# Layer 0's keys and queries as float32 products straight from X, four steps earlier

## The edit

The 64 columns of the key and query weights get a buffer of their own, WKQ, filled by a DMA that goes first; the input of batch 0 goes second, and the full weights of layer 0 third. The unit of keys and queries of layer 0 is now four float32 matmuls (two halves of 512 positions by two tiles of channels) that read WKQ and X themselves, not the split parts. For batch b+1 the unit, with the two engines' readings of it and the six DMAs behind them, stands in step 1 of batch b where it stood in step 5. The waits for the split input and weights move to the values, and GpSimd's shift of X, which overwrites it, waits for the unit. Layer 1 keeps its order.

```diff
+                WKQ = sb("WKQ", [PART, CT, 2 * K0], F32, stage)
...
-                            if i == 5 and b + 1 < B:
+                            if i == (5 if L1 else 1) and b + 1 < B:
                                 order += [("k", k, b + 1) for k in range(min(2, NQK))]
...
+                            def project_narrow(b):
+                                if b == 0:
+                                    e.wait_ge(wkq_loaded, 16)
+                                e.wait_ge(x_loaded[b], 16)
+                                slot = slot_taken(("k", 0, b))
+                                for h in range(2):
+                                    mv = slice(h * HALF, (h + 1) * HALF)
+                                    mm = split_products(e, psD[0:2 * K0, slot, mv],
+                                                        [(WKQ[:, t, :], X[:, b, t, mv]) for t in range(CT)])
+                                mm.then_inc(unit_full, 1)
...
                             def values(i, b):
                                 slot = slot_taken(("v", i, b))
+                                if not L1 and i == 0:
+                                    if b == 0:
+                                        e.wait_ge(w_low[layer], 1)
+                                    e.wait_ge(xh_done, CT * (b + 1))
+                                    e.wait_ge(xl_done, CT * (b + 1))
...
-                                    if not L1 and i == 5 and more:
+                                    if not L1 and i == 1 and more:
                                         project(0, b + 1)
...
-                                    if more and i == 5:
+                                    if more and i == (5 if L1 else 1):
                                         for k in range(min(2, NQK)):
                                             low(k, b + 1)
...
-                                    if more and i == 5:
+                                    if more and i == (5 if L1 else 1):
                                         for k in range(min(2, NQK)):
                                             high(k, b + 1)
...
                             def shift(b):
+                                e.wait_ge(unit_full, index["k", 0, b] + 1)
...
+                            e.dma_start(WKQ[:, :, :], w_dram[0][:, :, 0:2 * K0]).then_inc(wkq_loaded, 16)
+                            e.dma_start(X[:, 0], x_v[:, 0]).then_inc(x_loaded[0], 16)
                             e.dma_start(raw(0), w_dram[0]).then_inc(w_loaded[0], 16)
-                            e.dma_start(X[:, 0], x_v[:, 0]).then_inc(x_loaded[0], 16)
                             for tile, d in ((PAR, par_d), (ident, ident_d), (gmat, gmat_d)):
```

More of the change, by code:

```diff
@@ L165, in single_heads @@
                 raw_wp1 = XN[:, CT * 3 * C:].rearrange("p (t n) -> p t n", t=CT)
+                wkq_loaded = sem("wkq_loaded")
                 s_const, s_memset = sem("constants_loaded"), sem("memsets_done")
@@ L231, in slot_taken @@
                                 return k % 2
+                            def project_narrow(b):
[8 more added lines that the diff above has]
+                                mm.then_inc(unit_full, 1)
                             def project(i, b):
+                                if not L1:
+                                    return project_narrow(b)
                                 if i == 0:
@@ L238, in project @@
                                 slot = slot_taken(("k", i, b))
-                                width = PART if L1 else 2 * K0
-                                cols = slice(PART * i, PART * i + width)
+                                cols = slice(PART * i, PART * i + PART)
                                 for k, (ww, xx) in enumerate(((WH, XH), (WL, XH), (WH, XL))):
@@ L246, in project @@
                                         for t in range(CT):
-                                            mm = e.matmul(psD[0:width, slot, mv], ww[:, t, cols], xx[:, t, mv],
+                                            mm = e.matmul(psD[:, slot, mv], ww[:, t, cols], xx[:, t, mv],
                                                           start=(k == t == 0), stop=(k == 2 and t == CT - 1))
```

## The program it belongs to

```python
xf = x.reshape(b, c, n)                                    # 4, 256, 1024
q = jnp.einsum('kc,bcn->bkn', Wq, xf) + bq[None, :, None]  # 32 channels
k = jnp.einsum('kc,bcn->bkn', Wk, xf) + bk[None, :, None]  # 32 channels
v = jnp.einsum('dc,bcn->bdn', Wv, xf) + bv[None, :, None]  # 256 channels
energy = jnp.einsum('bki,bkj->bij', q, k)
attn = jax.nn.softmax(energy, axis=-1)
out = jnp.einsum('bcj,bij->bci', v, attn).reshape(b, c, h, w)
out = gamma * out + x
# then a batch norm over (0, 2, 3), and layers 1, 2 and 3
```

## The kernel as it stood

| | before |
|---|---|
| median of 3 runs | 1679.68 us (1677.83 to 1683.51) |
| the profiled execution's own time | 1676.54 us |
| span of that execution | 1674.8 us |
| PE busy | 1558.9 us (93%) |
| DVE busy | 1048.1 us (63%) |
| ACT busy | 875.8 us (52%) |
| POOL busy | 991.7 us (59%) |
| mean granted clock of TensorE | 0.966 |

### Profiler output for the unedited kernel

How to read it: one execution, slowest core, us unless ns; L and a number is a source line. 1 busy time by engine, 2 the same in 40 slices (tenths; PEclk the granted TensorE clock), 3 DMA queues, 4 the chain that set the end, 5 groups by cost and what they waited for, 6 DMA issues and landing times.

```text
span 1674.8 us, 22024 instructions
## 1 busy us (share of the span) xinstructions
PE 1558.9 (93%) x8318; PEld 1008.5 (60%) x8318; DVE 1048.1 (63%) x1666; ACT 875.8 (52%) x1456; POOL 991.7 (59%) x394
## 2 busy tenths in 40 slices
PE   4888869999999598999999999999999999999997
PEld 2777757888887455555555555555555556555532
DVE  3566545444544286777777777767777677777641
ACT  3444314343433236666656666665674765765752
POOL 1222221221213138788877877978879779869874
PEclk7999989999999779999999999999999999999998
DMA  4000000000000330311302303203113033033000
GB/s 156 20 19 7 13 1 0 1 1 0 20 1 0 89 76 2 76 42 35 77 17 60 77 1 95 56 21 76 35 44 76 11 92 76 1 102 72 31 1 25
DMA packets 31449, 67.22 MB, mean 40 GB/s; under 512 B 7472, under 2 KB 9328, under 8 KB 31344
## 3 DMA queue, kind: packets, MB, share of 16 engines
q1 hardware_dynamic: 31344, 65.82, 15.9%
HBM read 7.82 MB, written 4.19 MB: 7 GB/s over the span
## 4 chain that ended last, share of the span: by engine, by line
PE 54%; POOL 6%; DVE 3%; SPq 2%; ACT 1%; issue 1%; POOLq 0%; DMA 0%; DVEq 0%; ACTq 0%
PE psO L960 12%; PE psD L1033 12%; PE psD L89 11%; PE psA L1064 9%; PE psD L972 5%; POOL PA L1283 5%; PE psO L1064 5%; DVE BNS L1115 2%; ACT PR L1242 1%; SPq L1316 1%; SPq L1314 1%; POOL SL L1267 1%; DVE sums_turned L1094 0%; DVE A L1098 0%; DVE A L1100 0%
## 5 line engine op out<-in xcount | busy, mean ns | idle before, releaser
L1115 DVE TENSOR_REDUCE BNS<-psD 128x1 f32<-128x512 f32 x1024 | 638.3, 682 | 226.0 <-PE psD L1033 225.8
L1283 POOL TENSOR_TENSOR PA<-PA,PR 128x2048 f32<-128x2048 f32 x128 | 587.4, 4589 | 34.6 <-ACT PR L1242 19.5
L1242 ACT ACTIVATE PR<-psA 128x512 f32<-128x512 f32 x688 | 392.3, 604 | 237.4 <-PE psA L1064 216.5
L1033 PE MATMUL psD<-KS,QS 96*128 96x512 f32 x1024 | 417.7, 413 | 22.4 <-DMA QS<-SL 10.7
L1064 PE MATMUL psA<-QS,KS 97*128 97x512 f32 x688 | 291.1, 425 | 3.3 <-DMA QS<-MROW 1.6
L1242 ACT ACTIVATE PR<-psO 128x512 f32<-128x512 f32 x336 | 202.4, 602 | 162.2 <-PE psO L1064 162.2
L680 POOL TENSOR_SCALAR P<-P,RS 128x1024 f32<-128x1024 f32 x64 | 71.8, 1121 | 359.7 <-DVE RS L398 359.6
L960 PE MATMUL psO<-PR,V 128*32 128x512 f32 x2048 | 249.5, 604 | 8.2 <-DVE A L1100 6.3
L1033 PEld LDWEIGHTS psD<-KS,QS 96*128 96x128 f32 x1024 | 198.8, 195 | 77.5 <-DVE BNS L1115 17.5
L1283 POOL TENSOR_TENSOR PA<-PR 128x2048 f32<-128x2048 f32 x32 | 146.7, 4586 | 115.1 <-ACT PR L1242 115.1
L1064 PEld LDWEIGHTS psA<-QS,KS 97*128 97x128 f32 x688 | 130.8, 190 | 111.8 <-issue 57.4
(11 more groups left out here) (148 smaller groups left out, 2003.1 us busy)
## 6 DMA issues: line engine op xcount, KB each, us to landing
KS<-SH SPq DMA_DIRECT2D x128, 128.0 KB, 2.3
QS<-SH SPq DMA_DIRECT2D x128, 128.0 KB, 2.4
KS<-SL SPq DMA_DIRECT2D x64, 128.0 KB, 2.3
QS<-SL SPq DMA_DIRECT2D x64, 128.0 KB, 2.4
X<-x SPq DMA_DIRECT2D x4, 1024.0 KB, 7.6
out<-X SPq DMA_DIRECT2D x4, 1024.0 KB, 4.4
XN<-w SPq DMA_DIRECT2D x2, 768.0 KB, 8.0
KH<-KL SPq DMA_DIRECT2D x8, 128.0 KB, 2.3
```

The lines of the kernel that those rows point to most:

```text
L1033: mm = e.matmul(full, QS[0:STACK, group, int(u == "a"), q, tile * PART:(tile + 1) * PART], KS[0:STACK, group, q, h * HALF:(h + 1) * HALF], ...
L1115: top = e.tensor_reduce(MXH[:, h, q, tile:tile + 1], full, AX.X, ALU.max)
L1242: e.activation(PR[:, J % 4, (s % QUADH) * HALF:(s % QUADH + 1) * HALF], score_bank(s, p), ACT.Exp, scale=scale).then_inc(exp_done, 1)
L1283: e.tensor_tensor(PA[:, :], PR[:, (J - 1) % 4, :] if j == 1 else PA[:, :], PR[:, J % 4, :], ALU.add).then_inc(sum_done, 1)
```

## On the chip

The kernel needs nearly the same time, 0.45% less.

| | before | after |
|---|---|---|
| median | 1678.92 us (11 runs, 1676.06 to 1683.67) | 1671.10 us (11 runs, 1666.25 to 1675.32) |
| ratio, 95% interval | | 0.9955 [0.9944, 0.9967] |
| the profiled execution's own time | 1676.54 us | 1675.32 us |
| its span | 1674.8 us | 1673.5 us |
| its mean granted clock | 0.966 | 0.966 |

The change made the kernel 7.8 us faster. The two profiled executions differ by only 1.2 us: that of before lies near the low end of its kernel's runs, that of after is the longest of its eleven. The traces are therefore read for where time goes inside layer 0, and the medians for what it comes to.

The account below looks back on a forecast made before the run. TensorE was taken as the bound in layer 0. Removed waits and clock losses of 14 us, plus 2 at the start, less 1 and 1, gave 14 us: 1666 us, range 1660 to 1673.

Parts of the forecast that it names:

- Start: Start of layer 0: first unit waits only for X and the constants, 1 to 4 us sooner, say 2.
- Waits removed: Layer 0: TensorE's 2.4 us DMA wait at each of three boundaries and 1.6 us for XH go.
- so all this goes: Layer 0: DMAs land early, so boundary waits, clock losses and XH waits go: 3 × (2.4 + 1.7) + 1.6, 14 us.
- The clock: Layer 0's three batch boundaries: low clock after each idle, some 1.7 us of work lost each time, goes.
- Float32 products: Units in batches 1 and 2: four float32 products replace 2.8 us of matmuls, -0.9 to +1.0 us each.
- the dear end: Float32 unit at full clock: 3.8 us for four products, if true products run at half the transposes' rate.
- The strongest way to a slower time: Layer 0: float32 products at 2.5 us each at full clock, 5 at half; 1710 us; slower given 0.02.
- Batch 0: Batch 0: moved unit 3.8 to 7.6 us at 0.50 clock, 2.8 us leaves step 5; net +1 us.

Follow-up runs that it names:

- second set: The changed kernel run again without any edit, for a second trace: 1673.06 us, ratio 0.9964.

## Afterwards

### Why the prediction was right in direction and half the size

Forecast was 1666 us, in a range from 1660 to 1673; 1671.1 us was measured, and 1673.1 us in a second set. A gain of 14 us was forecast and 7.8 (second set 5.6) came.

- **The main cause of the outcome.** The kernel gained at the start and in batch 0 of layer 0, and nothing in batches 1 to 3, where the waits that were removed were paid back in new waits for VectorE, in dearer units and in a third stretch of low clock. In the traces layer 0's first PTL (the low part of the transposed attention weights, which VectorE makes in each step) comes 2.18 us earlier, 1.07 us in a second trace of the change. Batch 0 with the boundary behind it takes 45.49 and 46.49 us, where it took 48.89. Batches 1 to 3 take 138.35 and 138.20 us, where they took 137.12. So layer 0 ends 4.35 and 2.4 us earlier. The medians lie further apart, by 7.8 us (5.6 in the second set), and that goes with the clock. The mean granted clock is 0.9649 over 19 runs of before, 0.9679 over eleven and 0.9677 over seven runs of the change; 0.003 of 1675 us makes an estimate of 5 us, which is too high as far as the clock is low while TensorE has no work. Where in the kernel the clock is kept is only partly shown. Up to 60 us the traces lose 13.7 us to it before and 10.2 and 12.0 us after (one minus the clock, summed over windows of 1 us, part of it ahead of the first scores). The float32 unit in batch 0's step 1 can't be the whole reason, as 10.2 us were also lost with the unit back in step 5.
- **Start, forecast 1 to 4 us, say 2: right.** The first unit of keys and queries no longer waits for the split input, and starts at 7.90 us, not 10.15. The gain was 2.18 us in one trace and 1.07 in the other; the unit took 5.17 us in the one and 6.37 us in the other, inside the 3.8 to 7.6 us forecast, and that is the difference.
- **Waits removed, forecast 3 × 2.4 + 1.6 us: right as far as it goes.** All went; 15.2 us for the DMAs became 8.3, and 1.6 us for XH (the high part of the input, which ScalarE makes) became none.
- **The step that failed: "so all this goes".** TensorE ran into VectorE instead. Its waits for PTL grew from 12.9 to 16.7 us, with new ones of 1.04, 1.95 and 1.95 us in step 6, just behind where the moved unit had stood: VectorE makes the low part of the next input in step 4, for 2.36 us, ahead of the PTL that step 6 needs. With that work cut to 8 columns the kernel took 1665.5 us, and the waits for PTL fell to 13.2 us. In the change a wait of 1.0 us for the low part of the queries came in batch 0 as well. With the unit put back in step 5 the kernel took 1674.2 us: by the medians the move was worth 1 to 3 us, where the forecast had some 11 (three times 4.1 us, less 1 in batch 0). In a steady batch the whole change was worth nothing, 50.80 us before and 50.87 after: TensorE's waits for DMAs, XH and PTL fell from 5.8 to 4.8 us, and the unit is 0.76 us dearer.
- **The clock, forecast 3 × 1.7 us: failed.** It was taken to fall behind the wait for the DMAs at each boundary. In the trace of before only two of its three falls stood there; the third came behind a wait of 2.00 us for PTL in step 1 of batch 3. That wait, near 2 us, stands in step 1 of batches 1, 2 and 3 before and after. So three stretches of low clock, 5.1 us, were lost between 60 us and the end of layer 0 in the trace of before and in both of the change. With the wait in step 1 cut from 2.0 to 0.5 us none was left there, and the kernel took 1666.0 us; with the work on the low part cut as well, 1660.0 us. The granted clock reads 0.50 and 1.00 in the windows of 1 us, with mixed values only where the level changes. The stretches began at 127, 161 and 178 us in one trace of the change and at 78, 129 and 180 in another, and the first stretch of the kernel ended at 46 us before, at 35 and 38 us in the two traces of the change.
  The Trainium skill, "TensorE: Matmul & The Clock Gate", section "What's actually happening", has a table of two levels, 1.2 and 2.4 GHz, and says that the number of slow matmuls at a kernel's start varies from run to run. The traces agree with both.
- **Float32 products, forecast -0.9 to +1.0 us a unit in batches 1 and 2: right, near the dear end.** 3.58 us against 2.82, 0.76 us dearer. The strongest way to a slower time, 2.5 us a product, did not come: it is 0.90 us, four times the 0.23 us between starts of fp32r matmuls of as many columns. The Trainium skill, "FP8 and Floating Point Precision", section "TensorE Precision Notes", has a true float32 matmul go through the array in four passes. This trace agrees in time. The float32 transposes, at 0.12 us for 128 columns, run at twice that rate, so their own rate would have made a product too cheap; the dear end of the forecast, half their rate, was the right one.
- **Batch 0, forecast 1 us net loss: right within 1 us.** The moved unit took 4.64 us there and the stretch with it grew by 2.0 us, while the old one, 2.8 us, left step 5. With the boundary behind it, which was to save 4.1 us, batch 0 became 3.4 and 2.4 us shorter in the two traces, where 3.1 was forecast. Batches 1 to 3, which were to become some 9 us shorter, are where the forecast went wrong: they became 1.1 to 1.2 us longer.

What stays open: why the clock fell where it did, and which share of the estimated 5 us of clock belongs to layer 0. Only one execution of before was traced, and its granted clock, 0.966, lies at the top of its kernel's runs (0.964 to 0.966).

### What to carry to other kernels

When a wait is taken away, ask what the work that moves had been covering. Follow the engine that ends second in the same steps: here VectorE was late by almost as much as the DMAs, and took their place. Then count a loss of clock as saved only if no other wait of like length is left nearby, look in the trace of before for each fall that is to be saved, and compare a steady batch between the same two landmarks in both traces before believing the sum of waits.

### What the runs showed that was not expected

- A float32 matmul of 512 columns appears as two records, with starts 0.43 us apart at full clock, while a float32 transpose of 128 columns takes 0.12 us: half as long for each column.
- A kernel whose TensorE is 93% busy still lost 1.7 us each time that its clock fell behind a wait of only 2 us: three times between 60 us and the end of layer 0 in three of the traces, once or twice in three others, and never in the two where step 1's wait was cut to 0.5 us.
- The same kernel's runs, spread over 9 us (1666.25 to 1675.32), follow their granted clock: 0.966 at 1675.32 and 1672.41 us, 0.970 at 1666.25, 1670.12 and 1670.06 us. A single trace can lie several us from the median, and its clock says to which side.
- In the first 17 us the granted clock reads 1.00, yet four fp32r matmuls of the first unit of the kernel before take 1.74 us from start to start (10.15 to 11.89), 0.43 us each, where later ones take 0.23. The rows of the granted clock don't show the level of this first stretch.
